# Attention values in column-group blocks, and the small products moved between engines' gaps

### What does this kernel compute?

```python
x = x + retention(layernorm(x), ctx, ctx)
x = x + bitlinear(gelu(bitlinear(layernorm(x), w1)), w2)
# attention: q, k, v projections with biases
scores = jnp.einsum('bhqd,bhkd->bhqk', q, k) / jnp.sqrt(jnp.float32(D_K))
attn = jax.nn.softmax(scores, axis=-1)
ctx = jnp.einsum('bhqk,bhkd->bhqd', attn, v)
x = x + (ctx @ Wo.T + bo)
# butterfly feed-forward
h = x_norm @ W_exp + b_exp
h = butterfly(h, up_weights)
h = gelu(h + up_bias)
h = butterfly(h, down_weights)
x = x + (h @ W_con + b_con + down_bias)
```

### What does the change do?

- `values` takes a tuple of units. The second tile's two units are one block over four column groups, with one wait for both probability copies. The first tile's stay two blocks, and the two residual products stand between them. The semaphores of the sums and values now count once for a tile.
- The near down products (`mix_down_near`) each move one place forward. `down_low(0)` goes ahead of the second output projection and `down_low(1)` ahead of `up_mlp(0)`. The first two chunks of `down_mlp(0)` go ahead of `up_mlp(1)`.
- The copy of w_dn moves from VectorE to ScalarE, and the copies of the second tile's two units trade engines. The table load of Exp goes behind two mask copies of k, and `place_v(1)` goes ahead of `evacuate_xn(1)`.
- On VectorE `dequantise_g(0)` goes forward and `dequantise_g(1)` back, and `normalise3(0)` goes behind the second tile's division.
- The second warm-up block is three products of 256 columns, where it was two of 512.

```diff
--- before.py
+++ after.py
@@ -554,6 +554,11 @@
                 act.wait_ge(m_tr, 1)
                 nc.scalar.activation(xm_t[:, 0], xm_turned[0][:, 0:P], ACT.Copy).then_inc(m_xt[0], 1)
 
+            def evacuate_wdn():
+
+                act.wait_ge(f_dn, 1)
+                nc.scalar.activation(w_dn[:], dn_low.rearrange("p (c o) -> p c o", c=NC), ACT.Copy).then_inc(f_wdn, 1)
+
             def evacuate_wup():
 
                 act.wait_ge(f_upt, 1)
@@ -594,18 +599,18 @@
             round_g0(0)
             round_g0(1)
             quantise_g1()
-
-            load_table(ACT.Exp)
             spread_k(2)
             spread_k(3)
+
+            load_table(ACT.Exp)
             evacuate_xn(0)
             copy_bias()
             evacuate_up(0)
             evacuate_q(0)
             evacuate_up(1)
             place_v(0)
+            place_v(1)
             evacuate_xn(1)
-            place_v(1)
             evacuate_q(1)
             softmax_exp(0, 0)
             evacuate_dnrows()
@@ -614,11 +619,12 @@
             evacuate_pt(0, 1)
             softmax_exp(1, 0)
             softmax_exp(1, 1)
-            evacuate_pt(1, 1)
+            evacuate_pt(1, 0)
 
             load_table(ACT.Gelu)
             evacuate_wup()
             evacuate_xm0()
+            evacuate_wdn()
             gelu_up(0)
             gelu_up(1)
 
@@ -802,12 +808,12 @@
 
             def invert_weights(t):
 
-                dve.wait_ge(a_den, 2 * t + 2)
+                dve.wait_ge(a_den, t + 1)
                 nc.vector.reciprocal(rden[:, t], num_den[t][0]).then_inc(a_rd, 1)
 
             def divide_values(t):
 
-                dve.wait_ge(a_pv, 2 * t + 2)
+                dve.wait_ge(a_pv, t + 1)
                 dve.wait_ge(a_rd, t + 1)
                 nc.vector.tensor_tensor(ont[:, t], num_den[t][1], rden[:, t], ALU.mult).then_inc(a_ot, 1)
 
@@ -815,11 +821,6 @@
 
                 dve.wait_ge(m_tr, 2)
                 nc.vector.tensor_copy(xm_t[:, 1], xm_turned[1][:, 0:P]).then_inc(m_xt[1], 1)
-
-            def evacuate_wdn():
-
-                dve.wait_ge(f_dn, 1)
-                nc.vector.tensor_copy(w_dn[:], dn_low.rearrange("p (c o) -> p c o", c=NC)).then_inc(f_wdn, 1)
 
             def keep_x2(t):
 
@@ -872,14 +873,14 @@
             step_g(0)
             quantise_g0(0)
             quantise_g0(1)
+            dequantise_g(0)
             measure_g(1)
             step_g(1)
-            dequantise_g(0)
-            dequantise_g(1)
             add_ternary(0)
             raw_statistics(2, 0)
             statistics(2, 0)
             guard_variance(2, 0)
+            dequantise_g(1)
             round_g1()
             normalise2(0)
             add_ternary(1)
@@ -895,30 +896,29 @@
             subtract_max(1, 1)
             invert_weights(0)
             divide_values(0)
-            evacuate_pt(1, 0)
+            evacuate_pt(1, 1)
             raw_statistics(3, 0)
             statistics(3, 0)
             guard_variance(3, 0)
-            normalise3(0)
             invert_weights(1)
             divide_values(1)
+            normalise3(0)
             keep_x3(0)
             raw_statistics(3, 1)
             statistics(3, 1)
             guard_variance(3, 1)
             normalise3(1)
             evacuate_xm1()
-            evacuate_wdn()
             keep_x3(1)
             add_out(0)
             add_out(1)
 
         @block.tensor
         def _(pe):
-            def keep_warm(b, n):
+            def keep_warm(b, n, columns=512):
 
                 for _ in range(n):
-                    nc.tensor.matmul(bank[b], warm[:].broadcast_to([P, P]), warm[:].broadcast_to([P, 512]),
+                    nc.tensor.matmul(bank[b][:, 0:columns], warm[:].broadcast_to([P, P]), warm[:].broadcast_to([P, columns]),
                                      start=True, stop=True)
 
             def states(t, j):
@@ -1046,27 +1046,29 @@
                     last = nc.tensor.transpose(p_turned[u][:, c * P:(c + 1) * P], pe_[:, t, u, c * P:(c + 1) * P], ident[:])
                 last.then_inc(a_ptr, 1)
 
-            def values(t, u):
-
-                pe.wait_ge(a_pt[2 * t + u], 2)
+            def values(t, units=(0, 1)):
+
+                for u in units:
+                    pe.wait_ge(a_pt[2 * t + u], 2)
+                pe.wait_ge((x2_copied, a_sh)[t], (2, 4)[t])
                 pe.wait_ge(a_vz, 2)
-                pe.wait_ge((x2_copied, a_sh)[t], (2, 4)[t])
                 pe.wait_ge(oz_ok, 1)
+                groups = [(2 * u + g, u, g) for u in units for g in range(2)]
                 for w in range(2):
-                    for g in range(2):
-                        j = 2 * u + g
+                    for j, u, g in groups:
                         last = nc.tensor.matmul(num_den[t][0][j * R:(j + 1) * R], oz[:, w], pt[:, t, u, 2 * g + w],
                                                 start=(w == 0), stop=(w == 1))
-                last.then_inc(a_den, 1)
+                if 1 in units:
+                    last.then_inc(a_den, 1)
                 for c in range(2):
                     half = slice(c * S, (c + 1) * S)
                     for w in range(2):
-                        for g in range(2):
+                        for j, u, g in groups:
                             i = 2 * g + w
-                            j = 2 * u + g
                             last = nc.tensor.matmul(num_den[t][1][j * R:(j + 1) * R, half], vz[:, 2 * t + c, NC * u + i],
                                                     pt[:, t, u, i, half], start=(w == 0), stop=(w == 1))
-                last.then_inc(a_pv, 1)
+                if 1 in units:
+                    last.then_inc(a_pv, 1)
 
             def residual_o(t):
 
@@ -1169,7 +1171,7 @@
             residual_x(0)
             residual_x(1)
             pe.wait_ge(r_k[0], 1)
-            keep_warm(6, 2)
+            keep_warm(6, 3, 256)
             states(0, 0)
             states(0, 1)
             states(1, 0)
@@ -1196,39 +1198,39 @@
             transpose_gq(1, 0)
             transpose_gq(1, 1)
             up_low(1)
+            mix_down_near(0)
             ternary_out(1)
             transpose_xn(0)
-            mix_down_near(0)
+            mix_down_near(1)
             project_q(0)
-            mix_down_near(1)
+            mix_down_near(2)
             scores(0, 0)
             scores(0, 1)
             transpose_xn(1)
-            mix_down_near(2)
+            mix_down_near(3)
             project_q(1)
-            mix_down_near(3)
             scores(1, 0)
             transpose_p(0, 0)
             scores(1, 1)
             transpose_p(0, 1)
-            values(0, 0)
-            values(0, 1)
+            values(0, (0,))
+            residual_o(0)
+            residual_o(1)
+            values(0, (1,))
             transpose_p(1, 0)
             transpose_p(1, 1)
-            residual_o(0)
             project_o(0)
-            values(1, 0)
-            values(1, 1)
+            values(1)
             transpose_up()
-            residual_o(1)
+            down_low(0)
             project_o(1)
             transpose_xm(0)
-            down_low(0)
+            down_low(1)
             up_mlp(0)
             transpose_xm(1)
-            down_low(1)
+            down_mlp(0, (0, 1))
             up_mlp(1)
-            down_mlp(0, range(NC))
+            down_mlp(0, (2, 3))
             down_mlp(1, range(NC))
 
 
```

### What did one profiled run look like?

One profiled execution on the slowest core, in us unless ns is written; L12 is line 12 of the kernel. 1 busy time (PEld: TensorE's weight loads), 2 busy tenths in 40 slices (PEclk: granted clock), 3 DMA queues, 4 the chain that ended last, 5 costly groups with the idle time before them and its releaser, 6 DMA issues.

```text
span 44.2 us, 1017 instructions; the slowest of 8 cores (43.2 to 44.2 us)
## 1 busy us (share of the span) xinstructions
PE 38.9 (88%) x334; PEld 27.7 (63%) x334; DVE 30.0 (68%) x87; ACT 27.3 (62%) x66; POOL 28.7 (65%) x50
## 2 busy tenths in 40 slices
PE   1999999999999999979589999999999969799900
PEld 1242943479679573839358594489979668589700
DVE  0002996896989899987895699998993954481320
ACT  2900991773399479889998369879289332909000
POOL 4961997989944998899677999999994003100000
PEclk9999999999999999999999999999999999999999
DMA  0498989999997810000000000000000000000021
GB/s 0 30 313 85 130 199 278 274 304 301 316 319 254 356 59 0 0 0 22 0 0 0 0 7 0 0 7 15 0 0 0 0 0 0 0 0 0 0 63 56
DMA packets 1883, 3.74 MB, mean 85 GB/s; under 512 B 211, under 2 KB 982, under 8 KB 1878
## 3 DMA queue, kind: packets, MB, share of 16 engines
q1 hardware_dynamic: 1878, 3.69, 29.6%
HBM read 3.55 MB, written 0.13 MB: 83 GB/s over the span
## 4 chain that ended last, share of the span: by engine, by line
PE 58%; DVE 26%; issue 5%; POOL 3%; POOLq 1%; DVEq 0%
PE psum L921 10%; PE psum L928 9%; PE psum L943 9%; PE psum L1031 5%; PE psum L1111 5%; DVE rden L806 4%; PE psum L1163 4%; DVE amax L734 3%; DVE bst L668 3%; PE psum L1046 3%; POOL rstd L307 3%; PE psum L1152 2%; PE psum L1058 2%; PE psum L936 2%; DVE gq L757 2%
## 5 line engine op out<-in xcount | busy, mean ns | idle before, releaser
L307 POOL TENSOR_TENSOR rstd<-veps,neg_half 128x1 f32<-128x1 f32 x8 | 4.4, 554 | 4.9 <-DVE veps L678 4.6
L921 PE MATMUL psum<-warm 128*128 128x512 bf16 x14 | 5.8, 559 | 1.0 <-DVE warm L627 1.0
L943 PEld LDWEIGHTS psum<-pr,dg 128*128 128x128 f32 x32 | 4.0, 191 | 1.1 <-issue 1.0
L484 ACT ACT_TABLE_LOAD x3 | 3.8, 1283 | 0.8 <-PEq L1330 0.8
L928 PE MATMUL psum<-kv,prefix 128*128 128x512 f32 x8 | 4.2, 652 | 0.0
L943 PE MATMUL psum<-pr,dg 128*128 128x128 f32 x32 | 4.1, 278 | 0.0
L569 ACT ACTIVATE gt<-psum,b_up 128x128 f32<-128x128 f32 x8 | 2.3, 369 | 1.8 <-PE psum L1152 1.8
L921 PEld LDWEIGHTS psum<-warm 128*128 128x128 bf16 x14 | 1.6, 130 | 2.8 <-issue 1.7
L657 DVE TENSOR_TENSOR pr<-psum,q 128x512 f32<-128x512 f32 x4 | 2.8, 691 | 0.6 <-PE psum L928 0.6
L326 POOL TENSOR_TENSOR gup<-tree_pack_s,gup 128x32 f32<-128x32 f32 (+4 forms) x5 | 2.9, 570 | 0.4
L790 DVE TENSOR_REDUCE nmax<-psum 128x8 f32<-128x512 f32 x4 | 2.7, 682 | 0.3 <-PE psum L1031 0.3
(11 more groups left out here) (136 smaller groups left out, 104.4 us busy)
## 6 DMA issues: line engine op xcount, KB each, us to landing
tree_pack_s<-all_dram SPq DMA_DIRECT2D x1, 1016.0 KB, 8.8
w_pack_s<-all_dram SPq DMA_DIRECT2D x2, 256.0 KB, 5.9
diag_pack_s<-all_dram SPq DMA_DIRECT2D x1, 512.0 KB, 9.7
up_pack_s<-all_dram SPq DMA_DIRECT2D x1, 268.0 KB, 9.0
dn_pack_s<-all_dram SPq DMA_DIRECT2D x1, 260.0 KB, 6.7
k_pack_s<-all_dram SPq DMA_DIRECT2D x1, 256.0 KB, 3.3
ctx_pack_s<-all_dram SPq DMA_DIRECT2D x1, 196.0 KB, 6.7
attn_pack_s<-all_dram SPq DMA_DIRECT2D x1, 193.0 KB, 7.1
```

The costliest lines, as they stand in the source:

```text
L307: nc.gpsimd.tensor_tensor(rstd[:, n, one], veps[:, n, one], neg_half[:, one], ALU.pow).then_inc(rstd_ok[n], 1)
L484: nc.scalar.activation(scratch[:, 1:2], scratch[:, 0:1], function)
L921: nc.tensor.matmul(bank[b], warm[:].broadcast_to([P, P]), warm[:].broadcast_to([P, 512]), start=True, stop=True)
L943: last = nc.tensor.matmul(retained[t][:, 0:D], dg[:, t], pr0[:, t, d], start=False, stop=(d == HD - 1))
```

### How fast was the old version?

| | |
|---|---|
| median of 3 runs | 46.02 us (45.88 to 48.41) |
| the profiled execution's time | 45.89 us |
| its span on the slowest core | 44.2 us |
| the other cores' spans | 43.2 to 44.2 us |
| TensorE matmul busy | 38.9 us (88%) |
| VectorE busy | 30.0 us (68%) |
| GpSimd busy | 28.7 us (65%) |
| ScalarE busy | 27.3 us (62%) |
| chain that ended last | TensorE 58%, VectorE 26%, issue 5%, GpSimd 3% |
| granted TensorE clock | 1.0 on the slowest core |

### Did it help?

Faster: a run takes 1.1% less time than it did.

The changed kernel takes 45.45 us (median of 4 runs, 45.35 to 47.25) where the kernel before takes 45.95 (median of 4, one more run than in the table of before). The ratio is 0.9893, with a 95% interval of 0.9847 to 0.9938, so the change gives 0.50 us of 45.95, and between 0.28 and 0.70.

What follows compares the result with a forecast made beforehand. A chain of short dependent pieces, 58% held by TensorE, was taken to bound the kernel. 0.25 + 0.10 + 0.20 + 0.45 = 1.0 us off 46.02 gave 45.0, stated as 45.1 us, range 44.5 to 45.8.

Steps and rivals of the forecast that it cites:

- the reserve of 0.1: On the whole time: small gaps come back, so the summed 45.0 us was stated as 45.1 us.
- step two: Near down products ahead of project_q(0), bank free sooner: 0.15 us off, 0.05 back for the first tile's step factor.
- step three: Second tile's values as one block: starts about 0.25 later, reciprocal leaves the chain, output projection at about 35.6, 0.2 us off.
- Step one: Warm-up ahead of the first states: three products of 256 columns for two of 512, 0.25 us of 1.06 off.
- Step four: The end, down_mlp behind up_mlp: two chunks of eight fewer, 0.45 us of 1.80 off, second tile's GELU still ahead.
- The way to a slower time: Second tile 0.5 later, w_dn's copy ahead of GELU 0.6 more, 0.8 gained elsewhere: 46.3 us; over 2% slower, chance 0.04.

### Why the prediction came close, and which of its steps failed

**The time and its range.** Forecast was 45.1 us, in 44.5 to 45.8, and measured was 45.45 us against 45.95 before (ratio 0.9893, 0.9847 to 0.9938). The direction holds; the gain is half of the 1.0 us that the sum gave, and the reserve of 0.1 was too small. That the time lies in the range owes something to luck, as step two was too low by 0.22 and step three too high by 0.38.

**The main cause of the outcome.** The gain is half of the forecast because the two residual products were put between the first tile's two blocks of values, where they cost 0.84 us. With them moved out to just ahead of the output projection, and nothing else changed, the kernel took 44.62 us, 3% less than before the change and 0.83 less than with the whole change. What the change gains otherwise is told inside each core, counted from the first layer-norm statistics. Doing the first tile's first two down chunks ahead of the second tile's up products takes 0.45 us off the end: with them put back behind, the last output sum came at 30.61 us and not at 30.16. Freeing the near down products of their wait for ScalarE takes 0.32 off ahead of the scores (first row maximum at 13.50 us and not 13.82). Between there and the last statistics the other moves gain 0.66 and the residuals take 0.84, so the change loses 0.18. The sum is 0.59, and the last output sum came at 30.16 where it had been at 30.75.

**Step one, the warm-up: mis-sized.** The forecast took 0.25 us off in full for a quarter fewer columns. It took the quarter of 1.06 us, the length of the two records with their overlap, while they hold the chain for 0.85; the block came out 0.21 shorter. Alone on the kernel before, the three shorter products gave a ratio of 0.9999 (0.9953 to 1.0045). On two cores with an equal start 0.14 was left of the 0.21, and on four of eight cores the states waited for VectorE and not for the block. Below 0.2 it stays unresolved in the time.

**Step two, the near products: right in kind, too small.** The forecast took 0.15 off for them and put 0.05 back for the earlier dequantisation product. Measured were 0.32 together, and 0.35 with the near products and the table load of Exp alone put back. The dequantisation product, which was to cost 0.05, gained 0.15: with it put back alone the scores' first maximum came at 13.65 and not 13.50. The forecast had looked at what the move delays (the second tile's maximum) and not at what it lets go earlier (the first ternary sum, whose row before had waited 0.33 us for it).

**Step three, the values: the step that failed.** The forecast said that the second tile's block starts 0.25 later because the residuals delay the first tile and both copies must be in, and that 0.20 is still gained. Measured was a loss of 0.18. The block started 0.83 later, counted from the first statistics (22.38 and not 21.55), though the scores came 0.32 earlier. The residuals alone cost 0.84, three times the 0.25 and more. They hold TensorE for 0.64 between two blocks of 32-column groups, where the same four records take 0.45 elsewhere, and they part two blocks that otherwise overlap by 0.20. Nor were they free of the chain: the first tile's reciprocal started 20.06 us after the first statistics where it had been 19.55. Without them the same stage, from the row maximum to the last statistics, takes 10.68 us and not 11.52, against 11.34 before. The forecast had the start of the second output projection at 35.6 us, and the profile has it at 35.59. That is luck: 0.32 gained earlier hides what is lost here.

**The one block.** The forecast gave no time for the block's own length. It takes 1.09 us for 48 records where two blocks took 1.78 before. Put back as two blocks, everything behind is 0.18 later. The gain is less than the difference of the lengths, since one block has to wait for both copies. The forecast had the reciprocal leave the chain because the block's sums end earlier. It left, but the reciprocal of before had not waited for the sums: they ended at 34.03, and VectorE, busy with the first tile's normalisation, began it at 34.38. The change moved that normalisation behind it. This move and the rest hold 0.48 of the 0.66 that the stage gains without the residuals, by difference; no run takes them apart.

**Step four, the tail: right inside the cores.** 0.45 was forecast, as two chunks of eight of 1.80 us, and 0.45 was measured from the last statistics to the last output sum, with 12 records in 1.35 us. GELU did stay ahead: TensorE ran the 12 without a wait. With the tail put back in one piece the kernel took 45.64 us, only 0.19 more; the slowest core's span grew by 0.45 (43.4 to 43.85), and the part of the time outside it was 0.3 shorter, for a cause that is open.

**The way to a slower time** was to be the residuals and the wait for both copies pushing the second tile back by 0.5, with w_dn's copy on ScalarE taking 0.6 more. The first half of it happened, and more: the residuals cost 0.84, and the wait for both copies holds the block back by 0.44, which its shorter length makes good. The second did not: on the slowest core the copy of w_dn ran 36.73 to 37.33, as TensorE made the up products that the first GELU needs, also until 37.33; GELU started at 37.35, where before it had started at 37.50.

### What carries over to other kernels?

A small matmul of the full array should not be put between two blocks of column-group matmuls without a look at the chain. Here it cost its own time (0.45 us), 0.19 more for standing between other shapes, and the overlap of the blocks (0.20). Put it where the engine waits for another anyhow, here behind the transposes of the probabilities, where it was free. An operation of another tile ahead of the one that the chain needs next costs its wait too: here it stood ahead of a reciprocal by 0.35 us.

Where cores start at scattered times, compare stages from a common row inside each core. Here that told pieces of 0.15 us apart. And put the spans of the cores beside the time: the time of the slowest core hid a piece of 0.45 that its span showed.

### What did the runs show of the hardware that was not expected?

Four column groups at once cost hardly more than two. In the changed kernel 8 records of the sums (two groups) hold the chain for 0.56 us and 16 (four groups) for 0.64; 16 records of the values hold it for 0.45, and 32 also for 0.45. The Trainium skill, "TensorEngine Tiling (Array Packing)", Key Properties, says that different tiles can execute LdWeights and Matmul in parallel; these rows agree. One record's own duration is the same in either case (273 ns median), so the rate is to be read from the chain, not from the mean.

The granted clock reads 1.0 for the whole of the profile, yet the same warm-up product of 512 columns takes twice as long at the start as later. In the changed kernel the three of 256 columns at 6.07 stand for 768 columns, and the two at 16.91 for 1024:

```profile
6.07 0.63 PE psum L921 x3
6.70 2.58 PE psum L928 x6
...
16.91 0.43 PE psum L921 x2
```

768 columns in 0.63 us is 1.2 columns a nanosecond, the rate of the level of 1.2 GHz, and the 1024 columns at 16.91 in 0.43 us is 2.4, that of the other level. TensorE had been busy from 0.98 on, but for 0.27 us before 4.84. Before the change the two products at 5.55 also ran at the lower rate, 1024 columns in 0.85 us, and of the eight state records behind them the longest took 983 ns where the median is 592, so part of the states ran at the lower level too. The cores do not rise together: in the same profile the pair took 0.85 us from 5.43 on core 0 and 0.43 from 5.44 on core 3. What a column less of warm-up is worth thus differs by core by a factor of two.
